# Opening with t's halves interleaved, and ScalarE starting the first five quantization pieces of a group

**Trace summary.** One profiled execution on the slowest core, in us unless ns is written; L12 is line 12 of the kernel. 1 busy time (PEld: TensorE's weight loads), 2 busy tenths in 40 slices (PEclk: granted clock), 3 DMA queues, 4 the chain that ended last, 5 costly groups with the idle time before them and its releaser, 6 DMA issues.

```text
span 1781.9 us, 28161 instructions
## 1 busy us (share of the span) xinstructions
PE 1755.5 (99%) x8192; PEld 1466.2 (82%) x8192; DVE 1505.7 (85%) x2964; ACT 648.3 (36%) x815; POOL 155.6 (9%) x292
## 2 busy tenths in 40 slices
PE   6999999999999999999999999999999999999999
PEld 5788888888888888888888888888888888888887
DVE  5798997988898898987998998987999898896554
ACT  4433334324433334224433344224433343222321
POOL 4000000110000000010000001011000010000000
PEclk9899999999999999999999999999999999999999
DMA  7655543554555544454555545454444445445553
GB/s 213 191 175 180 164 135 132 180 173 130 193 178 170 157 150 146 167 165 149 185 170 174 163 120 179 155 167 146 158 154 144 141 129 182 152 144 193 188 189 101
DMA packets 161520, 288.87 MB, mean 162 GB/s; under 512 B 17938, under 2 KB 99490, under 8 KB 161074
## 3 DMA queue, kind: packets, MB, share of 16 engines
q1 hardware_dynamic: 149010, 256.96, 43.8%
q0 software_dynamic: 12448, 31.33, 7.0%
HBM read 266.91 MB, written 44.11 MB: 175 GB/s over the span
## 4 chain that ended last, share of the span: by engine, by line
PE 95%; DMA 2%; DVE 2%; SPq 1%; issue 1%; ACT 0%; DVEq 0%; ACTq 0%
PE gate_ps L1127 9%; PE gate_ps L1129 9%; PE gate_ps L1128 9%; PE up_ps L1127 8%; PE up_ps L1129 8%; PE up_ps L1128 8%; PE t_wide L1127 6%; PE out_ps L1127 6%; PE t_wide L1129 6%; PE t_wide L1128 6%; PE out_ps L1129 6%; PE out_ps L1128 6%; PE gate_ps L1157 2%; PE up_ps L1157 2%; PE t_wide L1242 1%; PE gate_ps L1242 1%
## 5 line engine op out<-in xcount | busy, mean ns | idle before, releaser
L559 ACT ACTIVATE w_hi<-w_raw 128x1024 fp32r<-128x1024 f32 x320 | 341.9, 1069 | 825.2 <-PE up_ps L1129 242.5
L764 DVE TENSOR_TENSOR w_lo<-w_raw,w_hi 128x1024 fp32r<-128x1024 f32 x300 | 366.7, 1222 | 129.2 <-ACT w_hi L559 125.6
L877 DVE COPY_PREDICATED room<-q_mask,code_ps 128x256 f32<-128x256 uint8 (+1 forms) x840 | 361.2, 480 | 2.9
L1127 PE MATMUL gate_ps<-x_both,w_hi 128*128 128x512 f32 (+1 forms) x712 | 282.8, 397 | 9.0 <-DVE x_both L771 9.0
L1129 PE MATMUL gate_ps<-x_both,w_lo 128*128 128x512 f32 (+1 forms) x712 | 279.4, 392 | 0.0
L1128 PE MATMUL gate_ps<-x_both,w_hi 128*128 128x512 f32 (+1 forms) x712 | 279.0, 392 | 0.0
L871 DVE TENSOR_SCALAR q_mask<-room,thr 128x256 uint8<-128x256 f32 (+1 forms) x840 | 271.8, 365 | 4.1 <-issue 3.4
L1127 PE MATMUL up_ps<-x_both,w_hi 128*128 128x512 f32 x672 | 262.7, 391 | 0.2 <-DVE w_lo L764 0.2
L1129 PE MATMUL up_ps<-x_both,w_lo 128*128 128x512 f32 x672 | 262.3, 390 | 0.0
L1128 PE MATMUL up_ps<-x_both,w_hi 128*128 128x512 f32 x672 | 262.2, 390 | 0.0
L1127 PEld LDWEIGHTS gate_ps<-x_both,w_hi 128*128 128x128 f32 x712 | 135.2, 190 | 35.5 <-DVE x_both L771 9.3
(11 more groups left out here) (163 smaller groups left out, 2398.7 us busy)
## 6 DMA issues: line engine op xcount, KB each, us to landing
w_raw<-w_in SPq DMA_DIRECT2D x268, 512.0 KB, 3.6
b_raw<-bgu_gathered SPq DMA_DIRECT2D x261, 128.0 KB, 2.5
w_raw<-weff_scratch SPq DMA_DIRECT2D x32, 512.0 KB, 4.1
bgu_gathered<-bgu_in SPq DMA_DIRECT2D x32, 352.0 KB
x_scratch<-x POOLq DMA_DIRECT2D x32, 256.0 KB, 4.0
out<-x SPq DMA_DIRECT2D x31, 256.0 KB, 2.6
ad_gathered<-ad_in SPq DMA_DIRECT2D x32, 192.0 KB
w_raw<-ad_gathered SPq DMA_DIRECT2D x12, 512.0 KB, 3.3
```

The lines of the kernel that those rows point to most:

```text
L559: return nc.scalar.activation(dst, src, ACT.Copy)
L764: done = nc.vector.tensor_tensor(by_tile(w_lo, c % SLOTS), raw_by_tile(c, last), f32(by_tile(w_hi, c % SLOTS)), ALU.subtract)
L877: add(lambda: nc.vector.copy_predicated(target, q_mask[:, 2 * (i % 3) + chain, 0:width], code_of.to_broadcast([P, width])), after=0, befor ...
L1127: mm(out_ap, w_hi_ap, m_hi, start=start, stop=False)
```

**Old kernel.**

| what | before |
|---|---|
| time, median of 3 (range) | 1784.68 us (1784.13 to 1785.88) |
| the profiled execution: time, span | 1783.46 us, 1781.9 us |
| TensorE (PE) busy | 1755.5 us, 99% |
| VectorE (DVE) busy | 1505.7 us, 85% |
| ScalarE (ACT) busy | 648.3 us, 36% |
| GpSimd (POOL) busy | 155.6 us, 9% |
| first 9 us of the span, PE busy | 0.00 us |
| 16.5 to 26 us, PE busy, granted clock | 8.10 of 9.50 us, 1.00 |
| 26 to 42 us, PE busy, granted clock | 10.40 of 16.00 us, 0.85 |
| 42 to 54 us, PE busy, granted clock | 8.68 of 12.00 us, 0.78 |
| 54 to 57 us, PE busy, granted clock | 2.01 of 3.00 us, 0.53 |
| 57 to 97 us, PE and DVE busy | 40.00 and 37.71 of 40.00 us |
| 440 to 456 us (second group's start), PE busy | 14.79 of 16.00 us |

**Reference program.**

```python
# layer 0, on x of 32 sequences x 64 tokens x 1024, an adapter index per sequence
gate = x @ W_gate.T + 0.5 * (x @ A_gate[i].T) @ B_gate[i].T     # 2752 wide, rank 16
up   = x @ W_up.T   + 0.5 * (x @ A_up[i].T) @ B_up[i].T
act  = silu(gate) * up
x    = x + act @ W_down.T + 0.5 * (act @ A_down[i].T) @ B_down[i].T
# layer 1: weight quantized to a codebook of 32 values
delta = 0.5 * lora_B @ lora_A                                   # rank 64
norm  = (weight + delta) / exp(scale_log)
cb    = codebook / max(abs(codebook))
quant = cb[searchsorted((cb[:-1] + cb[1:]) * 0.5, norm)]
w_eff = ((quant - norm) + norm) * exp(scale_log) + delta
x     = x + x @ w_eff.T
```

**Modification.** The first group's gate 0 and up 0 are now interleaved by parts of x, after 17 matmuls on zeros. The load of up 0 is issued after the first part of x, the second A unit's before the B rows; unit 4 goes to a buffer of its own (w_first), and B tile 1 of the first group is read from the inputs into b_second. The remaining B tiles of the first group are gathered in two parts. t is joined, summed, rounded and placed by halves (s = 0, 1), interleaved over ScalarE and VectorE, in every group. The codebook's steps stand together at the end of VectorE's first opening. In pieces 0 to 4 of each group ScalarE makes the halved update (q_delta) and the two fills with a code (q_acc, q_acc2), which VectorE made before. The loads of units and B tiles run two units further ahead, and the first group's loop of loads is unrolled.

The diff, cut to its core:

```diff
+WARM = 17
+EARLY = 6
...
+        w_first = gated[:, :, :].rearrange("p a n -> p (a n)")
+        b_second = x_raw[0:6 * RANK, :, :].rearrange("p a (b n) -> p (a b) n", n=2 * P)
...
+                if part.start == 0:
+                    load_unit(U_UP0, None, w_in[1, :, :])
...
             load_a_first(0)
+            sp.dma_start(w_first, w_in[4 - U_P, :, :]).then_inc(w_first_loaded, 16)
+            first += [adapter(0, b) for b in range(BG // 2, BG)]
+            load_a_first(1)
+
+            def load_b_rows(raw, n, part, loaded):
+                for b in part:
+                    rows = slice(b % 2 * RANK, b % 2 * RANK + RANK)
+                    sp.dma_start(raw[rows, b // 2, :],
+                                 bgu_in[first[b], n, :, :].rearrange("a r n -> (a r) n")).then_inc(loaded, 16)
+
+            def copy_b(raw, copied):
+                for c in range(1, 3):
+                    sp.dma_start(raw[32 * c:32 * c + 32, :, :], raw[0:32, :, :]).then_inc(copied, 16)
+
+            load_b_rows(b_raw, 0, range(BG), b_first_loaded)
+            wait(x_split, FIRST_PARTS[0].stop)
+            load_b_rows(b_second, 1, range(BG // 2), b_second_loaded)
+            wait(b_first_loaded, 16 * BG)
+            copy_b(b_raw, b_loaded)
+            load_unit(5, 0, w_in[5 - U_P, :, :])
+            load_b_rows(b_second, 1, range(BG // 2, BG), b_second_loaded)
+            load_unit(6, 0, w_in[6 - U_P, :, :])
             for b in range(BG):
-                rows = slice(b % 2 * RANK, b % 2 * RANK + RANK)
-                sp.dma_start(b_raw[rows, b // 2, :],
-                             bgu_in[first[b], 0, :, :].rearrange("a r n -> (a r) n")).then_inc(b_first_loaded, 16)
-            load_a_first(1)
-            load_unit(4, 0, w_in[4 - U_P, :, :])
-            wait(b_first_loaded, 16 * BG)
-            for c in range(1, 3):
-                sp.dma_start(b_raw[32 * c:32 * c + 32, :, :], b_raw[0:32, :, :]).then_inc(b_loaded, 16)
-            for b in range(BG):
-                if b == BG // 2:
-                    load_unit(5, 0, w_in[5 - U_P, :, :])
-                gather_b(0, b // 4, b % 4, first[b])
+                if b == 2:
+                    wait(b_second_loaded, 16 * BG)
+                    copy_b(b_second, b_second_copied)
+                if b == 6:
+                    load_unit(7, 0, w_in[7 - U_P, :, :])
+                gather_b(0, b // 4, b % 4, first[b], slice(2, EARLY), b_early_gathered)
 
...
+                def pairs(i):
                     for k in range(16):
-                        if k % 4 == 0:
-
+                        load_unit(8 + k, half + i * 8,
+                                  w_in[bass.ds(i * 16 + (8 + k - U_P), 1), :, :].rearrange("a p n -> (a p) n"))
+                        if k % 2 == 0:
+                            q = i * 8 + (2 + k // 2)
+                            if first_group and i == 0 and k == 0:
+                                wait(b_early_gathered, 16 * BG)
+                            if first_group and i == 0 and k == 2 * (EARLY - 2):
+                                wait(b_rest_gathered, 16 * BG)
+                            load_b(g * LN_B + q,
+                                   bgu_g[bass.ds(g, 1), bass.ds(q, 1), :, :, :].rearrange("a t r c n -> (a t r) c n"), 2 * P)
+                        if k % 4 == 1:
                             gather_d(g, i, k // 4, adapter(g, i * 4 + k // 4))
-                        if k % 4 == 2 and not last:
-
+                        if k % 4 == 3 and not last:
                             one = adapter(g + 1, i * 4 + k // 4)
                             gather_a(g + 1, i, k // 4, one)
                             gather_b(g + 1, i, k // 4, one)
-                        if k % 2 == 1:
-                            q = i * 8 + (k + 1) // 2
-                            load_b(g * LN_B + q,
-                                   bgu_g[bass.ds(g, 1), bass.ds(q, 1), :, :, :].rearrange("a t r c n -> (a t r) c n"), 2 * P)
-                        load_unit(6 + k, half + i * 8,
-                                  w_in[bass.ds(i * 16 + (6 + k - U_P), 1), :, :].rearrange("a p n -> (a p) n"))
+                        if first_group and i == 0 and k < BG:
+                            gather_b(0, k // 4, k % 4, first[k], slice(EARLY, FT), b_rest_gathered)
+
...
+            def lower_gu(g, s):
+
+                act.wait_ge(unit_done, g * U_FFN + (U_A + s + 1))
+                copy(by_pair(t_lower_rows, s), wide(NARROW, s)[:, :, 0, :]).then_inc(t_lower, 1)
+
+            def round_gu(g, s):
+                act.wait_ge(t_summed, 11 * g + 3 * s + 3)
+                for m in range(2):
+                    nc.scalar.activation(by_token(t_rounded, s, m), by_token(t_rest, s, m), ACT.Copy,
+                                         scale=mask_gu[0:NARROW, BG // 2 + m:BG // 2 + m + 1]).then_inc(t_rounded_s, 1)
+
+            def place_hi(g, s):
+
+                act.wait_ge(t_rounded_s, 5 * g + 2 * s + 2)
+                for c in range(2 - s):
+                    for m in range(2):
+                        last = copy(t_gu[32 * c:32 * c + 32, m, 2 * s:2 * s + 2, :],
+                                    f32(by_pair(t_rounded[32 * m:32 * m + 32, :], s)))
+                last.then_inc(t_hi_placed, 1)
...
+            act.wait_ge(zero_made, 1)
+            nc.scalar.activation(t_rounded[:, :], x1[:, 1, :], ACT.Silu).then_inc(zero_rounded, 1)
...
+                if part.start == 0:
+                    act.wait_ge(w_loaded[1], 16)
+                    for half in UP0_PARTS:
+                        copy(w_hi[:, U_UP0, half], w_raw[:, U_UP0, half]).then_inc(up_first_rounded, 1)
+            for c in (U_A, U_A + 1):
+                act.wait_ge(w_loaded[c % 2], 16 * (1 + BG // 2))
+                for hi, _, raw in a_parts(c):
+                    copy(hi, raw).then_inc(a_first_rounded, 1)
+                if c == U_A:
+                    round_ab(0, PIECES[0][1], q_b_first)
...
+            def opening(g, first=False):
+                base, half = g * U_FFN, g * (U_FFN // 2)
+
+                def done(v):
+                    act.wait_ge(unit_done, base + (v + 1))
+
+                done(U_G0)
+                if first:
+                    act.wait_ge(w_first_loaded, 16)
+                    copy(w_hi[:, 0, :], w_first).then_inc(w_rounded, 4)
+                    act.wait_ge(w_split, 5)
+                else:
+                    round_unit(4, half)
+                    round_b(g * LN_B, 2 * P)
+                    done(U_UP0)
+                    round_unit(5, half)
+                lower_gu(g, 0)
+                round_gu(g, 0)
+                lower_gu(g, 1)
+                place_hi(g, 0)
+                round_gu(g, 1)
+                if first:
+                    act.wait_ge(b_loaded, 32)
+                    copy(b_stack[:, :, :], b_raw[:, :, :]).then_inc(b_rounded, 1)
+                place_hi(g, 1)
+                if first:
+                    round_unit(5, half)
+                round_unit(6, half)
+                act.wait_ge(lora_done, g * FT + 1)
+                if first:
+                    act.wait_ge(b_second_copied, 32)
+                    copy(b_stack[:, :, :], b_second).then_inc(b_rounded, 1)
+                else:
+                    round_b(g * LN_B + 1, 2 * P)
+                silu_pair(g * FT, 0)
+                round_act(g * FT, 0, act_hi[:, 0:1, :])
+                round_unit(7, half)
...
+                def begin_piece(n, width):
+
+                    act.wait_ge(setup_step, SETUP_STEPS)
+                    act.wait_ge(delta_done, n + 1)
+                    act.wait_ge(q_step, n * QSTEPS + QSTEPS)
+                    nc.scalar.activation(q_delta[:, 0:width], t_ps[:, 0:width], ACT.Copy, scale=HALF)
+                    copy(q_acc2[:, 0:width], code[:, MID:MID + 1].to_broadcast([P, width]))
+                    copy(q_acc[:, 0:width], code[:, 0:1].to_broadcast([P, width])).then_inc(q_begun, 1)
+
...
+                            begin_piece(g * NPIECE + i, 256)
                         if k % 2 == 1:
                             q = i * 4 + (1 + k // 2)
...
+                if begun is None:
+                    add(lambda: nc.vector.tensor_scalar(delta, t_ps[:, 0:width], HALF, None, ALU.mult), before=inputs)
...
+                else:
+                    add(lambda: nc.vector.tensor_tensor(w, q_w[:, 0:width], delta, ALU.add), before=inputs, counts=2)
+                    add(lambda: nc.vector.tensor_tensor(w, w, q_recip[:, 0:width], ALU.mult), counts=3)
...
+            def place_lo(g, s):
+                dve.wait_ge(t_masked_s, 3 * g + s + 1)
+                dve.wait_ge(t_rounded_s, 5 * g + 2 * s + 2)
                 for m in range(2):
-                    last = nc.vector.tensor_copy(t_gu[LO, m, :, :],
-                                                 t_masked[32 * m:32 * m + 32, :].rearrange("r (s n) -> r s n", s=NPAIR))
+                    rows = slice(32 * m, 32 * m + 32)
```

(154 more changed lines are left out.)

178 lines of the change are left out of this document (87 added, 91 removed).

**Forecast.** TensorE was taken to bound the kernel, its matmuls filling 99% of the span. Waits of 11.3 us, low clock of about 8 and boundaries of about 2.5 made about 22 us, less 4 given back: 1767 us, range 1761 to 1775.

**Effect.** New time over old: 0.9924, so faster.

| what | before | after |
|---|---|---|
| time, median (range) | 1785.28 us (1784.13 to 1786.10), 4 runs | 1771.07 us (1770.59 to 1774.07), 4 runs |
| ratio of the times, 95% interval | | 0.9924 (0.9907 to 0.9942) |
| the profiled execution: time, span | 1783.46 us, 1781.9 us | 1774.07 us, 1772.5 us |

The change is 14.2 us faster by the medians. The two profiled executions differ by 9.4 us only: the one of after, 1774.07 us, is the longest of its four runs, and the one of before, 1783.46 us, is shorter than its four.

What follows compares the result with a forecast made beforehand.

Steps and rivals of the forecast that it cites:

- 4.5 us for the placed t should vanish: Opening, first adapter product: its 4.5 us wait vanishes, as placing t's second half hides behind the gate unit's 24 matmuls.
- 2.3 us for the second A unit should shrink: Opening: the 2.3 us wait for the second A unit shrinks, its load no longer queuing behind the B rows.
- 4.3 us for b_stack should mostly go: Opening: the 4.3 us wait mostly goes, as the second B tile is read from the inputs, not through the gather.
- 4 us back: Allowance of 4 us against the gain: codebook whole on VectorE before the first piece, so products or B tiles may be late.
- the 19.3 us of waits and clock: Opening: forecast gain of 11.3 us of waits plus about 8 us of low clock, before the allowance.
- 8 us of low clock: Opening: some ten slow matmuls after each of three idle stretches, and short products among them, cost about 8 us, an estimate.
- 2.5 us at the three group boundaries: Three later group boundaries: of waits of 2.6 + 0.9 us, about 2.5 us should go.
- Only frees VectorE, buys nothing directly: Turns of the pairs: three operations per piece moved to ScalarE gain nothing directly, as TensorE hardly waits there.
- The rival, ScalarE held by VectorE at each piece,: Pieces: ScalarE, held by VectorE's last step, delays silu; TensorE loses 1.3 us in 20 pieces, 26 us, 1789 us; slower 0.05.

**Why the prediction was right in its time, and wrong in how it got there.**

**The main cause.** Forecast were 1767 us with a range of 1761 to 1775; measured were 1771.07 us against 1785.28, a gain of 14.2 us where some 18 were forecast. The opening makes the gain: by the start of the second group the changed kernel was 10.6 us ahead. It is faster because its last wait in the opening, about 4.3 us for b_stack in both kernels, ends at nearly the same time (56.73 against 54.99 us) but holds the third adapter product instead of the second. One pair of units takes 11.8 us at full pace (69.70 to 81.52 us before). Less the 1.74 us by which the wait ends later, and with 0.5 us less of low clock behind it (the next pair took 14.23 us instead of 14.71), this is 10.6 us, the lead measured. What has changed is how much work stands behind the gather of B: before, the second product needed it, now only the third does. This last link, B tile 1 read straight from the inputs, was not undone by itself, and neither were the warm-up matmuls and the earlier load of the second A unit; it is argued from the traces. For it speaks that with the old wait for t put back, so that the first product came at 37.97 us instead of 40.67 before, the second still ran at 47.63 us without a wait.

**"4.5 us for the placed t should vanish": they did, but they were not a term of the sum.** The wait fell to 0.6 us. In the kernel before, ScalarE had stood 5.63 us at the rounding of unit 5, whose load had been queued among the gathers, before it came to t. When ScalarE was made to round unit 5 ahead of t again, the first product waited 5.96 us, and yet the second group began only 0.75 us later (the kernel took 1773.16 us against 1786.57 of before). The later wait fell from 4.25 to 0.16 us, and without it the next pair ran in 11.93 us instead of 14.23. The same edit in a kernel without the gather and with the codebook moved cost 6.7 us there and 7.5 us in the median (1774.44 against 1766.99 us). So a wait that comes ahead of a later wait is absorbed by that later one, and by the low clock that no longer follows it, where the later one ends by other work.

**"2.3 us for the second A unit should shrink": they are gone,** but they too stood ahead of that last wait, and what they are worth by themselves was not measured.

**"4.3 us for b_stack should mostly go": this step failed.** The wait moved by one product and stayed 4.25 us, with the low clock behind it: the granted clock was 0.54 from 57 to 62 us. I had named the reason, products or B tiles late behind the codebook, and gave 4 us back for it, but left out that the clock falls with it. Two chains end there nearly together. One is the gather of B tiles 2 to 5: the load queue waited 5.5 us for it, and unit 9's load was issued behind it. The other is VectorE's codebook, 4.2 us. With the codebook moved away the wait was still 3.6 us. With the gather left out it was 2.4 us. With both out (the four B tiles then come from rows of the weights, so the output is another) it was none, and the kernel took 1766.99 us, 19.0 us less than before. TensorE then began the second group 17.1 us sooner, against the 19.3 us of waits and clock that I had summed for the opening. So the size of the sum was about right for a kernel in which this step holds. With it failed, the opening won 10.6 us by the profiled executions, where 15.3 were forecast (19.3 less the 4 given back); only the width of the range covers the rest.

**"8 us of low clock": partly.** Behind the 17 warm-up matmuls the first real ones started 0.23 us apart, and at 41 to 45 us the granted clock was 1.00. The stretch behind the last wait stayed slow, as above. From the first matmul of the t units to the fourth product, the same matmuls took 4.8 us less of TensorE's time at the higher clock, and the waits 5.2 us less of the 11.1 that stood there.

**"2.5 us at the three group boundaries": wrong for two of three.** The waits for t there are gone, but new ones of 1.3 and 1.5 us stand at the third product of the second and third group, and these two groups lost 1.3 and 1.4 us against before; with the 1.5 us that the rest of the kernel won, the profiled executions lost 1.2 us behind the opening, where 2.5 were to be won. From 453 to 457 us, behind the first of them, the granted clock was 0.65. The change put the opening at the end of the loop over groups, so that ScalarE and VectorE jump back in the middle of a group's hurried start; ScalarE then did nothing for 6.0 and 6.2 us. With the opening at the head of the loop this gap was gone, and the second group took 392.1 us instead of 395.2. The time stayed 1771.02 us, as the third group then waited 2.3 us for t and layer 1 began with a wait of 1.7 us. What fills the gap is not shown to the end: in each of the two, the DMA queue that the profile names "instruction" moved four packets of 0.01 MB, and with the jump moved away none there, so that the loading of code is likely; which engine they were for the profile does not tell. The fourth group, reached without a jump, had no such wait in any run.

**"Only frees VectorE, buys nothing directly": right within the measurement.** With ScalarE's operations undone the kernel took 1773.52 us against 1785.37, a ratio of 0.9926 against the change's 0.9924, and its profiled span was 1772.7 against 1772.5 us. The Trainium skill (Perfetto Trace Analysis, Optimizing Scalar/DVE Operations) says that moving work to ScalarE may make sense where VectorE is saturated. Here VectorE was 94% busy from 57 to 97 us before the change, but TensorE did not wait for it there, and no gain was seen.

**The rival, ScalarE held by VectorE at each piece,** did not happen: between the opening and the second group (57.00 to 423.50 us) TensorE was busy 366.50 of 366.50 us.

What stays open: the profiled execution of the changed kernel lasted 1774.07 us, its three other runs 1770.6 to 1771.3. A group with no wait at its start took 392.1 to 392.2 us, one with a wait and the low clock behind it 395.2 to 396.0, and one with a wait but no low clock 393.8 to 394.1 (in runs of three other variants). Such differences would fit, but those three runs left no trace.

**What to carry to other kernels.**

Waits of one engine add up only if nothing later waits for something that ends by other work. So follow the last wait of a stretch back to its source first, and ask of each earlier wait whether the last one would swallow its gain: here a wait of 6 us put ahead of the first product moved the second group's start by 0.75 us with the last chain in place, and by 6.7 us without it. When two chains end within a few microseconds, taking out one shows little; take out both before calling either harmless. And when code is moved from the head of a loop body to its tail, look where the jump back now falls, and put it where the engine would wait anyway.

**What the runs showed of the hardware that I had not expected.**

A short wait of TensorE can be followed by a stretch at a low clock, and need not be. The changed kernel and the variants that kept its loop have 15 waits of 1.25 to 2.1 us at the third product of the second and third group. Behind 11 of them the granted clock fell, to a mean of 0.66 to 0.71 over the next five microseconds; behind four (1.44, 1.50, 1.51 and 1.71 us) it stayed at 1.00. Behind the wait of 1.3 us at 452.68 us it was 0.65 from 453 to 457 us. A group with the wait alone took 393.8 to 394.1 us, with the low clock too 395.2 to 396.0, with neither 392.1 to 392.2. Two waits of 2.3 and 1.7 us in the variant with the opening at the head of the loop left the clock at 1.00 as well, and so did the waits of 0.9 and 0.3 us at the first and second product of the second group before the change (434 to 468 us). What decides it these runs do not show.

ScalarE took 4.6 to 6.9 us from one instruction to the next across the jump back of the loop that ends with the opening, with nothing to wait for in the profile. At 4.6 us TensorE did not notice; from 6 us on it waited 1.25 to 2.1 us.
